# A fused perceiver layer (cross attention, top-8 attention, routed FFN): the own part of the second attention goes into its weights, Gelu reads PSUM, and the step, the drain, the prologue and the loads are reordered

## What was changed

The message path of the second attention is written in another way. Before, GpSimd made `hg = h * (gain * mix) + gbias` and `hm = h * (gain * (1 - mix))`, TensorE made `att @ hm` and VectorE added `hg` to it from PSUM into `y`, which Gelu read. Now GpSimd makes `hm = h * gain + gbias`, and `mix` makes the weights `att * (1 - mix) + mix * I` (two 128x32 operations on GpSimd between the weights and their transposition); rows of the softmax sum to one, so `mixed @ hm` is the whole argument of Gelu, which ScalarE reads from PSUM. `y`, `hg` and VectorE's addition are gone. `p_xnT` moves from `b5` to `b6`, with new waits on `b6` (`x1_r`, `hT_cp`, `xnT_cp`). The first step is taken out of the loop, and the order of work in the steps, in the drain (not shown beyond its start) and of the loads is new on all engines: among others the transposes of `xn` follow the first context product, the transposes of the probabilities and the queries come ahead of the similarities, and the weights of the prologue are loaded by two queues, with the waits for them split.

```diff
+        gain = sb("gain", [P, D])
         gbias = sb("gbias", [P, D])
-        gain_msg = sb("gain_msg", [P, D])
-        gain_self = sb("gain_self", [P, D])
+        own_part = sb("own_part", [P, T])
...
         p_oT = b4[:, 0:D]
-        p_xnT = b5[:, 0:D]
+        p_xnT = b6[:, 0:D]
         p_simqk = b5[:, 0:T + 2 * H]
         p_sim = p_simqk[:, 0:T]
         p_scoreB = b5[:, 0:T]
-        p_msg = b5[:, 0:D]
+        p_msg = [(b4 if g == NG - 2 else b5)[:, 0:D] for g in range(NG)]
         p_hT = b6[:, 0:D]
...
             def rstd_out(g):
                 rstd(g, mv3, ve3, rs3, "mv3_r", "ve3_r", "rs3_r")
 
-            def self_part(g):
+            def messages(g):
+
                 pool.wait_ge(S["h_r"], g + 1)
-                at_least(pool, S["y_r"], g - 1)
-                pool.tensor_tensor(hg[:, g % 2, :], h[:, g % 2, :], gain_self[:], ALU.mult).then_inc(S["hg_m"], 1)
-                pool.wait_ge(S["hg_m"], g + 1)
-                pool.tensor_tensor(hg[:, g % 2, :], hg[:, g % 2, :], gbias[:], ALU.add).then_inc(S["hg_r"], 1)
                 at_least(pool, S["msg_mm"], g - 1)
-                pool.tensor_tensor(hm[:, g % 2, :], h[:, g % 2, :], gain_msg[:], ALU.mult).then_inc(S["hm_r"], 1)
-
-            for s in range(NG):
+                pool.tensor_tensor(hm[:, g % 2, :], h[:, g % 2, :], gain[:], ALU.mult).then_inc(S["hm_m"], 1)
+                pool.wait_ge(S["hm_m"], g + 1)
+                pool.tensor_tensor(hm[:, g % 2, :], hm[:, g % 2, :], gbias[:], ALU.add).then_inc(S["hm_r"], 1)
+
+            def mix(g):
+                pool.wait_ge(S["att_r"], g + 1)
+                at_least(pool, S["attT_cp"], g)
+                pool.tensor_scalar(mixed[:], att[:], sc[:, 3:4], None, ALU.mult).then_inc(S["others_r"], 1)
+                pool.wait_ge(S["others_r"], g + 1)
+                pool.tensor_tensor(mixed[:], mixed[:], own_part[:], ALU.add).then_inc(S["mixed_r"], 1)
+
+            rstd_x(1)
+            normal_x(1)
+            pool.wait_ge(S["w_ld"], 16 * W_LOADS)
+            add_bv(0)
+            add_bv(1)
+            last_key(0)
+            masks()
+            for s in range(1, NG):
                 last_key(s)
                 if s >= 2:
                     rstd_h(s - 2)
                     base(s - 2)
-                if s + 1 < NG:
-                    rstd(s + 1, mv1, ve1, rs1, "mv1_r", "ve1_r", "rs1_r")
-                if s >= 1:
-                    last_value(s - 1)
+                if s == 3:
+                    own_parts()
+                if s >= 3:
+                    mix(s - 3)
+                if s >= 2:
+                    messages(s - 2)
+                if s >= 6:
+                    if s % 2 == 0:
+                        count_pair(s // 2 - 3)
+                        tokens_of(s // 2 - 3)
+                    else:
+                        scatter(s // 2 - 3, (0,) if s + 1 < NG else (0, 1))
+                last_value(s - 1)
+                if s == NG - 1:
+                    gather(0)
                 if s >= 4:
                     rstd_out(s - 4)
-                if s >= 6 and s % 2 == 0:
-                    count_pair(s // 2 - 3)
                 if s + 1 < NG:
+                    rstd_x(s + 1)
                     normal_x(s + 1)
                     add_bv(s + 1)
-                if s >= 2:
-                    self_part(s - 2)
-                if s == 0:
-                    late_constants()
-                if s == NG - 1:
-                    gather(0)
-                if s >= 7 and s % 2:
-                    scatter(s // 2 - 3)
-
+                if s in (2, 3):
+                    no_tokens(s - 2)
+                if s >= 7 and s % 2 and s + 1 < NG:
+                    scatter(s // 2 - 3, (1,))
+
...
+            load_last(0, 0)
+            sp.dma_start(bv[:], a["L0_xattn_bv"].partition_broadcast(P)).then_inc(S["w_ld"], 16)
+            sp.dma_start(Wv[:], rows(a["L0_xattn_Wv"])).then_inc(S["w_ld"], 16)
+            sp.wait_ge(S["ctxT_r"], 2)
+            load_by_feature(1, 1)
+            sp.dma_start(gain[:], a["L0_attn_gain"].partition_broadcast(P)).then_inc(S["w_ld"], 16)
+            sp.dma_start(gbias[:], a["L0_attn_bias"].partition_broadcast(P)).then_inc(S["w_ld"], 16)
+            sp.dma_start(X[:, 2:4, :], x_v[:, 2:4, :]).then_inc(S["xnext_ld"], 16)
+            sp.dma_start(Wroute[:], rows(a["L0_ffn_Wr"])).then_inc(S["w_ld"], 16)
             load_ctx(1, 1)
-
-            sp.wait_ge(S["w_ld"], 16 * W_LOADS)
-            for g in range(2):
-                load_last(g, g)
-            sp.dma_start(X[:, 2:NG, :], x_v[:, 2:NG, :]).then_inc(S["xrest_ld"], 16)
-
+            load_last(1, 1)
+            sp.wait_ge(S["ctxT_r"], 3)
+            load_by_feature(2, 0)
...
                 v.wait_ge(S["rsumB_r"], g + 1)
-                at_least(v, S["attT_cp"], g)
+                at_least(v, S["others_r"], g)
                 v.tensor_scalar(att[:], expB[:], rsumB[:, 0:1], 0.0, ALU.mult, ALU.max).then_inc(S["att_r"], 1)
 
             def weights_T(g):
-                v.wait_ge(S["att_r"], g + 1)
+                v.wait_ge(S["mixed_r"], g + 1)
                 at_least(v, S["msg_mm"], g)
-                v.transpose(attT[:], att[:]).then_inc(S["attT_cp"], 1)
+                v.transpose(attT[:], mixed[:]).then_inc(S["attT_cp"], 1)
 
...
-            def message(g):
-                v.wait_ge(S["msg_mm"], g + 1)
-                v.wait_ge(S["hg_r"], g + 1)
-                at_least(v, S["gelu_r"], g)
-                v.tensor_tensor(y[:], p_msg, hg[:, g % 2, :], ALU.add).then_inc(S["y_r"], 1)
...
+            for s in range(1, NG):
                 if s >= 2:
                     residual_stats(s - 2)
                     residual_moments(s - 2)
-                if s >= 1:
-                    ctx_turned(s, 1)
+                ctx_turned(s, 1)
+                if s + 1 < NG:
+                    next_stats(s + 1)
                 if s >= 2:
                     normal_h(s - 2)
                 if s >= 3:
                     inverse_sumB(s - 3)
-                if s + 1 < NG:
-                    stats_x(s + 1)
-                if s >= 3:
                     weights(s - 3)
-                if s + 1 < NG:
-                    v.wait_ge(S["xn_r"], s + 1)
-                    moments(s + 1, st1, mv1, "st1_r", "mv1_r")
-                if s >= 1:
-                    score_max(s - 1)
-                if s >= 3:
-                    weights_T(s - 3)
-                whole(s, 0)
-                if s >= 1:
-                    inverse_sumA(s - 1)
-                fraction(s, 0)
-                if s == 0:
-                    last_turned()
-                    small_copies()
-                    scalars()
+                score_max(s - 1)
                 if s >= 6:
                     if s % 2 == 0:
                         route(s // 2 - 3)
                     else:
+                        places(s // 2 - 3)
                         probability(s // 2 - 3)
-                        places(s // 2 - 3)
-                if s == 15:
...
+                if s >= 4:
+                    residual_out(s - 4)
+                if s + 1 < NG:
+                    next_moments(s + 1)
+                else:
+                    plan_rows(1)
+                if s >= 4:
+                    out_stats(s - 4)
                 if s >= 2:
                     masked(s - 2)
-                whole(s, 1)
-                if s >= 2:
-                    top(s - 2)
-                fraction(s, 1)
-                if s >= 2:
-                    mark(s - 2)
-                    picks(s - 2)
-                if s >= 1:
-                    mean_value(s - 1)
-                if s >= 4:
-                    residual_out(s - 4)
-                if s >= 2:
-                    select(s - 2)
                 if s >= 4:
                     out_moments(s - 4)
                 if s >= 2:
-                    selected_max(s - 2)
-                if s + 1 < NG:
-                    ctx_turned(s + 1, 0)
-                if s == 15:
-                    plan_rows(1)
+                    small_turned(s - 2)
+                    top(s - 2)
+                whole(s, 1)
+                if s >= 2:
+                    mark(s - 2)
+                fraction(s, 1)
                 if s >= 4:
                     normal_out(s - 4)
+                mean_value(s - 1)
+                if s >= 2:
+                    picks(s - 2)
+                whole(s, 2)
+                if s >= 2:
+                    select(s - 2)
+                fraction(s, 2)
+                whole(s, 3)
+                if s >= 2:
+                    selected_max(s - 2)
+                fraction(s, 3)
+                residual(s - 1)
+                if s >= 4:
+                    logits_copy(s - 4)
+                if s == 1:
+                    scalars()
                 if s == 13:
                     plan_experts(0)
                 if s == 14:
                     plan_rows(0)
                     plan_used(0)
```

(245 more changed lines are left out.)

286 lines of the change are left out of this document (149 added, 137 removed).

## What the kernel has to compute

```python
# x (64, 32, 256), ctx_1024 (64, 257, 256), all float32
x = x + xattn(layernorm(x), ctx)         # K_hat = cos(K Wr + br), softmax(Q K_hat) V
x = x + attn(layernorm(x))               # below; its input is called x there
x = x + ffn(layernorm(x))                # 8 experts, one per token, 256 -> 1024 -> 256

def attn(x, W_q, W_k, gain, bias, log_mix, log_scale):
    mix = sigmoid(log_mix)
    scale = softplus(log_scale) + 0.01
    A = causal_topk_adjacency(x, 8)
    score = where(A < 0.5, -1e9, q @ k.T / sqrt(32))
    attn = softmax(score)
    msg = attn @ x
    blended = mix * x + (1.0 - mix) * msg
    return gelu(blended * gain + bias) * scale
```

## The kernel as it stood

| | us |
|---|---|
| median of three executions (lowest, highest) | 482.03 (481.74, 483.29) |
| the profiled execution, its own time | 479.15 |
| span of its trace | 477.3 |
| TensorE matmuls busy in the span | 420.0 (88%) |
| VectorE busy | 275.9 (58%) |
| ScalarE busy | 257.5 (54%) |
| GpSimd busy | 216.4 (45%) |

### Its profile

The page is one execution under the profiler, slowest core; times in us unless marked ns, Lnnn a source line. Parts: engine busy times, 40 slices in busy tenths (PEclk is TensorE's granted clock), DMA queues, the critical chain, the costliest instruction groups (busy, mean ns, idle before and its releaser), DMA issues. The chain is left out here.

```text
span 477.3 us, 10300 instructions
## 1 busy us (share of the span) xinstructions
PE 420.0 (88%) x3121; PEld 286.7 (60%) x3121; DVE 275.9 (58%) x856; ACT 257.5 (54%) x573; POOL 216.4 (45%) x358
## 2 busy tenths in 40 slices
PE   6767999999969969979877879968999999999992
PEld 6424454445425425434433456857999999999991
DVE  2536887989878868968969946755321221222220
ACT  1455777788847848848756755526232232332330
POOL 1663552765575566556646445364233232222110
PEclk9797999999999989989989989989999999999997
DMA  9996696896775766758776452455679546556100
GB/s 193 309 297 173 153 229 174 222 200 169 194 190 145 197 173 164 224 123 204 227 168 190 167 209 71 162 175 203 209 249 346 186 176 225 172 199 231 33 0 0
DMA packets 119433, 87.45 MB, mean 183 GB/s; under 512 B 78606, under 2 KB 109072, under 8 KB 119252
## 3 DMA queue, kind: packets, MB, share of 16 engines
q1 hardware_dynamic: 111828, 75.82, 56.8%
q0 software_dynamic: 3744, 9.46, 5.7%
q10 hardware_dynamic: 3808, 1.52, 1.5%
HBM read 79.15 MB, written 8.53 MB: 184 GB/s over the span
## 5 line engine op out<-in xcount | busy, mean ns | idle before, releaser
L1206 ACT ACTIVATE XF<-pT,b_now 128x128 f32<-128x128 f32 x184 | 52.2, 369 | 91.0 <-PE pT L1407 91.0
L1407 PEld LDWEIGHTS pT<-XF,stage 128*128 128x128 f32 x736 | 87.8, 195 | 3.9 <-issue 1.7
L1407 PE MATMUL pT<-XF,stage 128*128 128x128 f32 x736 | 89.4, 280 | 0.7 <-issue 0.4
L1420 PE MATMUL pK<-W,XF 128*128 x368 | 85.0, 381 | 2.8 <-ACT XF L1206 2.1
L1420 PEld LDWEIGHTS pK<-W,XF 128*128 128x128 f32 x368 | 67.5, 190 | 11.8 <-issue 3.7
L1382 PE MATMUL pK<-stage,Wkr 128*128 128x512 f32 x128 | 67.7, 656 | 0.0
L305 POOL TENSOR_SCALAR ve<-mv 128x1 f32<-128x1 f32 x48 | 10.9, 227 | 115.1 <-DVE mv L640 115.0
L1382 PE MATMUL pT<-stage,Wkr 128*128 128x512 f32 x128 | 61.6, 605 | 0.0
L1179 ACT ACTIVATE stage<-stage 128x512 f32<-128x512 f32 x64 | 38.7, 627 | 26.1 <-DVE stage L721 26.0
L721 DVE TENSOR_TENSOR stage<-stage 128x512 f32<-128x512 f32 x64 | 49.5, 774 | 0.8
L402 POOL DMA_INDIRECT out_dram<-XF,token_i x23 | 23.1, 1004 | 56.5 <-DVE XF L847 50.4
(11 more groups left out here) (190 smaller groups left out, 679.5 us busy)
## 6 DMA issues: line engine op xcount, KB each, us to landing
stage<-in_L_ffn_W_dram SPq DMA_DIRECT2D x23, 1024.0 KB, 5.1
stage<-in_ctx_dram SPq DMA_DIRECT2D x32, 512.0 KB, 5.1
XF<-in_ctx_dram SPq DMA_DIRECT2D x252, 64.0 KB, 2.3
W<-in_L_ffn_W_dram SPq DMA_DIRECT2D x8, 1024.0 KB, 6.1
rows_by_token<-rows_out SPq DMA_DIRECT2D x16, 256.5 KB
ctx_last<-in_ctx_dram SPq DMA_DIRECT2D x64, 32.0 KB, 4.5
X<-in_x_dram SPq DMA_DIRECT2D x1, 1792.0 KB, 12.6
tokens_by_expert<-no_token POOLq DMA_DIRECT2D x2, 576.0 KB, 8.1
```

Source lines behind the costliest of these rows:

```text
L1206: ins = act.activation(f_hT[b][:, n * P:(n + 1) * P], pT[i][:, (n % 4) * P:(n % 4 + 1) * P], ACT.Gelu, bias=b1_now[:, b, n:n + 1])
L1407: mm = pe.matmul(pT[i][:, (n % 4) * P:(n % 4 + 1) * P], W1[q][:, c, n * P:(n + 1) * P], f_inT[:, q % 2, c * P:(c + 1) * P], start=c == 0, ...
L1420: mm = pe.matmul(p_out, f_hT[q % 2][:, n * P:(n + 1) * P], W2[:, bass.ds(e, 1), n, :].rearrange("p o d -> p (o d)"), start=n == 0, stop=n ...
```

## Forecast, written ahead of the run

TensorE was taken to set the pace in the steps. Gains of 8.2 - 3 + 2 + 4 + 1 = 12.2 us, less 1 us for two small GpSimd operations, made 11 us: predicted 471 us, range 461 to 482.

## On the chip

New time over old: 0.9315, so faster.

| | before, us | after, us |
|---|---|---|
| median of four executions (lowest, highest) | 482.66 (481.74, 483.33) | 449.94 (447.93, 450.29) |
| span of the trace | 477.3 | 447.6 |

The ratio after to before is 0.9315, 95% interval 0.9281 to 0.9349: 32.7 us less by the medians, 29.7 us less by the spans. TensorE's matmuls are busy 413.9 us of 447.6, where they were busy 420.0 of 477.3: 6.1 us less for the same number of matmuls (3,121). Its idle time shrank by far more, from 57.3 to 33.7 us.

A forecast was written before the change was run, and what follows sets the result against it.

The forecast's parts named there:

- The 8.2 us waited for y go, and 3 us come back: In the steps: TensorE's 8.2 us wait before xn's transposes goes, but 3 us is lost again waiting for h.
- VectorE's shed operation, fewer products on GpSimd and the new order take 2 us off the wait for h: In the steps: one VectorE operation fewer per group, two GpSimd products for three and reordered statistics save 2 of 13.6 us.
- The prologue returns 4 us of 9.8: Prologue: split weight waits and ordered loads return about 4 us of TensorE's 4.3 (context) and 5.5 us (first probabilities).
- The drain has 4.3 us idle in its first 20 us and gives 1 us: Drain: of 4.3 us idle in its first 20 us, a better order may give 1 us.
- 1 us is lost to the two small operations between the weights and their transposition: In the message path: 1 us taken off the gain for two small GpSimd operations between the weights and their transposition.
- The strongest way to the other side: Longer weights chain stalls VectorE about 0.7 us in 13 steps, delaying h and TensorE; with reuse waits, 488 us; slower 0.12.

## Looking back

### Why the prediction was wrong

The prediction said faster, 471 us with a range of 461 to 482; the kernel took 449.94 us, below the range. The direction was right, the gain of 32.7 us was three times the forecast 11, and its main part came from a place that the sum had priced at 2 us.

**The main cause.** In the kernel before, GpSimd ended every odd step from step 7 on with a token copy and two indirect transfers, 3.5 us, directly ahead of the small power that the layer norm of h needs in the next step. Moments are the mean and variance that the norm needs. In step 8 those of h were ready at 135.95 us and the power started at 139.46 us; TensorE stood idle for 3.22 us, and then ran its context product in 3.17 us instead of 1.88, at a granted clock of 0.57 over the product and a mean of 0.91 over the step. So steps 8, 10, 12 and 14 took 19.1 to 20.9 us where the steps between them took 15.1 to 15.8. The change issues one of the two transfers earlier in the step and makes the products of the messages early, and these four steps take 13.9 to 15.2 us: 20.5 of the 29.7 us by which the span fell. In the kernel before, moving GpSimd's three products of the messages to an early place in the step, and nothing else, gave 461.05 us beside 483.51; its four long steps came down by 14.6 us together. Moving only the indirect transfers behind the power of h gave 469.64 us beside 481.61. Putting GpSimd's products, token copy and transfers back in their old places in the changed kernel, with every other engine's order as changed, gave 470.55 us where it had 449.94, with the four steps at 17.8 to 19.2 us again. The prediction's sum has no term of its own for this: its 2 us off the wait for h counted which operations GpSimd and VectorE shed, not what stood ahead of the power.

**"The 8.2 us waited for y go, and 3 us come back."** This step failed outright. With xn's transposes moved to the other tile and behind the context product, and all else as before, the kernel took 489.44 us, 1.5% more than before. The wait for y did vanish, but over the steps from 60 us on the wait for h rose from 13.4 to 17.9 us, and waits of 3.9 us for the copy of h's transposes and 2.4 us for the residual came up. With the indirect transfers moved behind the power of h as well, the kernel took 471.93 us, no less than the 469.64 us with the transfers moved alone. Our reading is that y was only one place where TensorE stood while it waited for work further up the chain; no run isolates that. The prediction named this return and put it at 3 of 8.2 us. In these runs it was all of it and more, and in the changed kernel, where the wait for y is gone too, steps 2 to 7 took 86.3 us where they had taken 86.5.

**"VectorE's shed operation, fewer products on GpSimd and the new order take 2 us off the wait for h."** This is the term under which the main gain fell, and it was too small by a factor of ten: 2 us where the four long steps gave 20.5. It named the fewer products but neither their place nor the transfers, so only a part of the mechanism was foreseen. The wait for h fell from 13.6 to 2.4 us, and with it went the loss that its row doesn't show: after a wait of 3.2 us the matmuls of a step were busy 15.77 us instead of 14.29. Such a step was 4 us longer than its neighbour, not 3.2. The clue was in the table of waits: 10 waits that sum to 13.6 us with a longest of 3.2 us need not be an even loss; four of them make 11.8 us, and the question was what is different in those steps. A mean over 60 us of steps hides the pattern; the starts of one instruction per step (15.1, 19.2, 15.1, 19.1 us) show it at once.

**"The prologue returns 4 us of 9.8."** The right place, and the size about right. The first two steps took 27.06 us instead of 33.48, 6.4 us less, and the waits of 5.5 us for the first probabilities and 4.3 us for a context load no longer stand among TensorE's waits there. Over the traces of all the kernels these two steps took 33.5 to 34.8 us with the old prologue and 27.1 to 29.5 us with the new one, so the return is between 4.0 and 7.8 us. Which of the reordered loads and first operations did it was not tried.

**"The drain has 4.3 us idle in its first 20 us and gives 1 us."** The stretch that was read, 300 to 320 us, isn't the drain's first 20 us: the last step starts at 259.84 us, and from 280 to 300 us TensorE was idle 1.3 us. From the last copy of xn's transposes to the end the kernels took 217.5 and 217.2 us: nothing worth naming.

**"1 us is lost to the two small operations between the weights and their transposition."** Not seen as a loss. The two operations took 0.39 and 0.25 us at the median. With the whole message path of before put back into the changed kernel it took 453.04 us, 3.1 us more, with overlapping intervals of the ratios (0.9319 to 0.9424 against 0.9281 to 0.9349). The strongest way to the other side, that this longer chain would hold up VectorE in every step, did not happen: from 60 to 230 us VectorE waited for the mixed weights twice, 1.8 us together, and TensorE is busy 60.00 us of the 60 us from 120 to 180.

**What stays open.** With GpSimd's three products moved early the trace of the kernel before is still 13.9 us longer than that of the changed kernel. Of this, 7.8 us lie in the first two steps, 5.9 in steps 8, 10, 12 and 14, 0.4 in steps 9, 11 and 13 and 2.3 behind the last copy of xn; steps 2 to 7 are 2.4 us shorter there than in the changed kernel. The arithmetic of the messages is worth about 3 us of the whole, by the run that put it back. Which of the other changes gives the rest was not separated; one of them is that GpSimd normalises xn in another form (1240 ns before, 554 ns after, at the median, and one small operation of 0.24 us more). That form was kept in the run with GpSimd's old order, where the long steps came back. A run that issued the indirect transfers behind the power of h gained 15.5 us up to the last copy of xn and lost 6.6 us of it again in the drain; what brought that loss was not isolated.

### What to carry to other kernels

Date each turn of a software pipeline by one instruction per turn, and compare the turns before reading any mean: four turns in sixteen that are 4 us longer point to the work that only they have, or, as here, that only the turn ahead of them has. A slow or rarely needed piece on a helper engine (here 3.5 us of indirect transfers on an engine 45% busy) is better placed right behind that engine's part of the critical chain, or early in the turn, than just ahead of it. And a wait recorded on one tile can come back elsewhere in full, as it did here, while the chain that sets the turn is no shorter.

### What the runs showed of the hardware

The costs of idle time of TensorE were not proportional. With GpSimd's products moved early TensorE waited 1.43 us for h in step 8; the granted clock of the step stayed at 1.00 and the context product behind the wait took 1.88 us. In the kernel before the wait was 3.22 us and the product took 3.17 us. In the changed kernel with GpSimd's old order a wait of 3.09 us was followed by 3.32 us for the same product, and in step 12 of the same execution one of 2.97 us was followed by 1.88 us. Waits of about 3 us thus fell on either side.

GpSimd's normalisation of xn (128x256) took 1240 ns at the median as subtract and multiply with the mean read out of the moments, and 554 ns as add and multiply with the negated mean in a tile of its own; the first form took no less than 1233 ns in any of 16 instances. Operation and operand changed together, so which of them did it is open.

GpSimd's multiplication of two tensors of 128x256 took 722 ns at the least. The Trainium skill, "GPSIMD Engine Reference", section "Elementwise — side-by-side cycle accounting", gives about 2.6 cycles per element for an operation on two tensors; at the 1.2 GHz that the same page gives for the engine, that is an estimate of 555 ns for 256 elements. The 722 ns of the trace leave 167 ns for whatever else the operation does, and no run here took the two apart.
